# Rotary keys without the fold product: the halves exchanged on VectorE and added on GpSimd

**Trace summary.** One profiled execution on the slowest core, in us unless ns is written; L12 is line 12 of the kernel. 1 busy time (PEld: TensorE's weight loads), 2 busy tenths in 40 slices (PEclk: granted clock), 3 DMA queues, 4 the chain that ended last, 5 costly groups with the idle time before them and its releaser, 6 DMA issues. The chain is left out here.

```text
span 1315.5 us, 25288 instructions
## 1 busy us (share of the span) xinstructions
PE 1250.8 (95%) x8175; PEld 1006.5 (77%) x8194; DVE 935.6 (71%) x2520; ACT 810.6 (62%) x1691; POOL 779.8 (59%) x609
## 2 busy tenths in 40 slices
PE   6999958999999999999999999979999998899998
PEld 5777747899999999999999999767887886444444
DVE  6656646766666666666666666389999998788885
ACT  5633337877777777777777777245545555566665
POOL 5223348878777877877777778134455554344342
PEclk9999989999999999999999999989999999999999
DMA  7527775444444443443444444351211110000000
GB/s 263 201 97 248 232 237 167 139 143 138 134 130 141 142 136 126 147 142 125 142 140 137 130 138 139 104 209 51 72 48 48 48 48 1 9 24 24 21 19 32
DMA packets 109447, 153.76 MB, mean 117 GB/s; under 512 B 8912, under 2 KB 83024, under 8 KB 107344
## 3 DMA queue, kind: packets, MB, share of 16 engines
q1 hardware_dynamic: 109392, 153.05, 36.1%
HBM read 119.46 MB, written 33.55 MB: 116 GB/s over the span
## 5 line engine op out<-in xcount | busy, mean ns | idle before, releaser
L1203 PE MATMUL ps<-wvo,yt 128*128 128x512 f32 x768 | 209.3, 409 | 1.6 <-DVE yt L946 1.6
L878 POOL TENSOR_TENSOR stage<-stage,rinv 128x1024 f32<-128x1024 f32 x64 | 121.3, 1895 | 121.0 <-ACT stage L1054 113.6
L1203 PEld LDWEIGHTS ps<-wvo,yt 128*128 128x128 f32 x768 | 144.2, 188 | 34.5 <-DVE yt L946 2.0
L1046 ACT ACTIVATE stage<-stage,nb 128x257 f32<-128x257 f32 x256 | 127.5, 500 | 54.0 <-DVE nb L960 54.0
L1650 PE MATMUL s_ps<-self_wqkv,s_xnt 128*128 128x512 f32 x576 | 143.8, 404 | 3.1 <-ACT s_xnt L1564 1.8
L861 POOL TENSOR_TENSOR queries_or_context<-cx,queries_or_context 128x1028 fp32r<-128x1028 f32 x63 | 138.1, 2193 | 0.1
L1650 PEld LDWEIGHTS s_ps<-self_wqkv,s_xnt 128*128 128x128 f32 x576 | 107.2, 190 | 30.1 <-ACT self_wqkv L1621 1.8
L1157 PE MATMUL ps<-kvt,qn 128*128 128x256 f32 x768 | 128.4, 289 | 0.9 <-POOL qn L872 0.9
L937 DVE TENSOR_TENSOR pt<-ps,pt 128x512 fp32r<-128x512 f32 x128 | 88.3, 691 | 54.9 <-ACT pt L1073 52.9
L960 DVE CUSTOM_DVE_ANT_0 stage<-ps,stage 128x256 f32<-128x256 f32 x256 | 109.8, 480 | 8.8 <-issue 8.7
L1134 PE MATMUL ps<-queries_or_context,wkvc 128*128 128x258 f32 x768 | 104.3, 286 | 10.6 <-PEq L319 10.6
(11 more groups left out here) (226 smaller groups left out, 3174.0 us busy)
## 6 DMA issues: line engine op xcount, KB each, us to landing
cx<-in_ctxT SPq DMA_DIRECT2D x64, 514.0 KB, 4.2
qn_d<-stage SPq DMA_DIRECT2D x8, 2048.0 KB, 6.4
stage<-qn_d SPq DMA_DIRECT2D x128, 128.0 KB, 2.3
stage<-qr_d SPq DMA_DIRECT2D x128, 128.0 KB, 2.7
stage<-in_Wffn SPq DMA_DIRECT2D x64, 192.0 KB, 2.8
stage<-in_Wffn SPq DMA_DIRECT2D x16, 768.0 KB, 4.7
qr_d<-ln_buf SPq DMA_DIRECT2D x32, 256.0 KB, 4.6
ln_buf<-in_x SPq DMA_DIRECT2D x16, 256.0 KB, 6.0
```

The source lines that it names most:

```text
L878: pool.tensor_tensor(pr[:, u, :, 0:LM], pr[:, u, :, 0:LM], rinv[:, u, :].rearrange("p (a b) -> p a b", b=1).to_broadcast([P, 4, LM]), ALU. ...
L1046: last = act.activation(pr[:, u, g, :], pr[:, u, g, :], ACT.Exp, bias=nb[:, u, g:g + 1], scale=-1.0, accum_out=rsum[:, u, g:g + 1])
L1203: last = pe.matmul(CB, yt[:, ty, b, k, :], wvo[:, a, head(k), :], start=(k + i == 0), stop=(k == H - 1 and i == 2))
```

**Starting point.**

| | before |
|---|---|
| time, median of 3 runs | 1317.64 us (1316.18 to 1318.53) |
| the profiled execution's own time | 1317.35 us |
| its span in the profile | 1315.5 us |
| TensorE busy | 1250.8 us, 95% |
| VectorE busy | 935.6 us, 71% |
| ScalarE busy | 810.6 us, 62% |
| GpSimd busy | 779.8 us, 59% |
| key stage, 570 to 720 us: PE, DVE, ACT, POOL busy | 150.00, 100.45, 112.33, 117.52 us of 150 |

**Task.**

```python
B, Lq, Lk = 64, 32, 257; H, HD = 16, 128; KVC, QC, R = 128, 192, 64
def _rope(x, L):
    half = x.shape[-1] // 2
    x1, x2 = x[..., :half], x[..., half:]
    return concatenate([x1 * cos - x2 * sin, x1 * sin + x2 * cos], axis=-1)
kv_c = kv @ W_kvc
k_rope = _rope(kv_c @ W_kr, lk)
scores = (einsum('bhqd,bkhd->bhqk', q_nope, k_nope) + einsum('bhqr,bkr->bhqk', q_rope, k_rope)) * scale
scores = where(good[:, None], scores, NEG)      # a window of 9 keys that ends at seg_id
attn = softmax(scores)
out = einsum('bhqk,bkhd->bqhd', attn, v).reshape(b, lq, H * HD) @ W_o
```

**Patch.** The fold product and ScalarE's shift of the multiplied keys are gone. VectorE multiplies all 257 columns as before and, in two more instructions of 64 partitions each, writes the same products a second time with the partition halves exchanged. GpSimd adds the two copies, as the first thing in its slot. ScalarE makes the high part of the rotary key from that sum, with the last key's column (whose table is scaled by -0.5 once, at the start) as its bias, and does so behind both copies of the turned probabilities; VectorE makes the low part behind both of its low probabilities. TensorE makes one head of the out-product in the first place of a slot where it made two, and three behind the turned probabilities where it made two.

```diff
@@
-    fold = sb("fold", [P, P])
...
@@ -739,9 +736,8 @@
     kvt = sb("kvt", [P, 2, LK + 1], F32R)
     kv_last = sb("kv_last", [P, 4])
     kvr = sb("kvr", [P, 4, 2, KT, KVC], F32R)
-    kp = sb("kp", [P, LM])
-    kp_last = sb("kp_last", [P, 1])
-    kps = sb("kps", [P, LM])
+    kp = sb("kp", [P, 2, LK])
+    kps = sb("kps", [P, LK])
     krot = sb("krot", [P, LM], F32R)
     krot_lo = sb("krot_lo", [P, LM], F32R)
     qn_l = e.stage[:, 2048:3072].rearrange("p (u n) -> p u n", u=2)
@@ -768,7 +764,7 @@
     qnh_s, qnl_s = sem("queries_high"), sem("queries_low")
     qrh_s, qrl_s = sem("rotary_queries_high"), sem("rotary_queries_low")
     kv_done, kvh_s, kvt_s = sem("kv_done"), sem("kvt_high"), sem("kvt_ready")
-    kr_done, kp_s, kps_s, fold_s = sem("kr_done"), sem("kp_rotated"), sem("kp_shifted"), sem("kp_folded")
+    kr_done, kp_s, kps_s, tk_s = sem("kr_done"), sem("kp_multiplied"), sem("kp_added"), sem("key_table_scaled")
     krh_s, krl_s = sem("rotary_keys_high"), sem("rotary_keys_low")
     kvr_done, kvr_cp = sem("kvr_done"), sem("kvr_copied")
     s_done = sem("scores_done")
@@ -788,7 +784,7 @@
         for s in range(8):
             yield s, 8 * p + s, 2 * p + s // 4, s % 4
 
-    FIRST = {0: 6, 1: 10, 2: 14, 3: 2}
+    FIRST = {0: 7, 1: 11, 2: 15, 3: 3}
     SECOND = {0: 8, 1: 12, 2: 0, 3: 4}
 
     with ExitStack() as pctx:
@@ -873,6 +869,11 @@
                     pool.wait_ge(qrh_s, m + 1)
                     pool.tensor_tensor(qrt[0:R, u, :], qr_l[0:R, u, :], qrt[0:R, u, :].bitcast(F32), ALU.subtract).then_inc(qrl_s, 1)
 
+                def add_keys(n):
+                    pool.wait_ge(kp_s, n + 1)
+                    after(pool, krl_s, n)
+                    pool.tensor_tensor(kps[:], kp[:, 0, :], kp[:, 1, :], ALU.add).then_inc(kps_s, 1)
+
                 def scale_probs(m, u):
                     pool.wait_ge(rinv_s, m + 1)
                     pool.tensor_tensor(pr[:, u, :, 0:LM], pr[:, u, :, 0:LM], rinv[:, u, :].rearrange("p (a b) -> p a b", b=1).to_broadcast([P, 4, LM]),
@@ -883,6 +884,7 @@
                     lastp = isinstance(p, int) and p == PAIRS - 1
                     for s, n, t, j in slots(p):
                         more = not (lastp and s == 7)
+                        add_keys(n)
                         if more:
                             pool.wait_ge(dist_s, n + 2)
                             after(pool, nb_s, n)
@@ -925,12 +927,16 @@
 
                 def rotary_keys(n):
                     dve.wait_ge(kr_done, n + 1)
-                    dve.scalar_tensor_tensor(kp[:], KR[:, 0:LM], KR[:, LM:LK], tk[:, 0:LM], ALU.add, ALU.mult)
-                    dve.scalar_tensor_tensor(kp_last[:], KR[:, LM:LK], -1.0, tk[:, LM:LK], ALU.mult, ALU.mult).then_inc(kp_s, 1)
+                    after(dve, kps_s, n)
+                    dve.scalar_tensor_tensor(kp[:, 0, :], KR[:, 0:LK], KR[:, LM:LK], tk[:], ALU.add, ALU.mult)
+                    for a, b in ((slice(0, R), slice(R, P)), (slice(R, P), slice(0, R))):
+                        last = dve.scalar_tensor_tensor(kp[a, 1, :], KR[b, 0:LK], KR[b, LM:LK], tk[b, :], ALU.add, ALU.mult)
+                    last.then_inc(kp_s, 1)
 
                 def rotary_keys_low(n):
                     dve.wait_ge(krh_s, n + 1)
-                    dve.tensor_tensor(krot_lo[R:P, :], KR[R:P, 0:LM], krot[R:P, :].bitcast(F32), ALU.subtract).then_inc(krl_s, 1)
+                    dve.scalar_tensor_tensor(krot_lo[R:P, :], kps[R:P, 0:LM], kps[R:P, LM:LK], krot[R:P, :].bitcast(F32),
+                                             ALU.add, ALU.subtract).then_inc(krl_s, 1)
 
                 def probs_low(m, k):
                     dve.wait_ge((t0_cp, t1_cp)[k], m + 1)
@@ -989,21 +995,22 @@
                         latent_keys(n, j)
                         if one:
                             inverse(n - 1, 1 - u)
-                        rotary_keys(n)
                         if three:
                             tile, jb = back_tile(t, j)
                             out_low(n - 3, tile, (s // 4 + (0 if j == 3 else 1)) % 2, jb)
+                        rotary_keys(n)
                         if j == 2 and not (isinstance(p, int) and t < 2):
                             residual(t - 2, s // 4, 16 * p)
                         if two:
                             probs_low(n - 2, 0)
+                            probs_low(n - 2, 1)
                         rotary_keys_low(n)
-                        if two:
-                            probs_low(n - 2, 1)
                         weight_sum(p, n, s)
                         masked_scores(n, u)
 
                 window_centres(0)
+                dve.tensor_scalar(tk[:, LM:LK], tk[:, LM:LK], -0.5, None, ALU.mult).then_inc(tk_s, 1)
+                dve.wait_ge(tk_s, 1)
                 dve.memset(krot_lo[0:R, :].bitcast(F32), 0.0)
                 pair(0)
                 with dve.Fori(1, PAIRS - 1) as p:
@@ -1058,13 +1065,10 @@
                     after(act, o_done, n - 3)
                     act.copy(kvr[:, j].rearrange("p a k c -> p (a k c)"), KVT).then_inc(kvr_cp, 1)
 
-                def shifted_keys(n):
-                    act.wait_ge(kp_s, n + 1)
-                    act.activation(kps[:], kp[:], ACT.Identity, bias=kp_last[:, 0:1]).then_inc(kps_s, 1)
-
                 def rotary_keys_high(n):
-                    act.wait_ge(fold_s, n + 1)
-                    act.copy(krot[:], KR[:, 0:LM]).then_inc(krh_s, 1)
+                    act.wait_ge(kps_s, n + 1)
+                    after(act, s_done, 2 * n)
+                    act.activation(krot[:], kps[:, 0:LM], ACT.Identity, bias=kps[:, LM:LK]).then_inc(krh_s, 1)
 
                 def copy_probs(m, k):
                     act.wait_ge((t0_done, t1_done)[k], m + 1)
@@ -1096,12 +1100,10 @@
                         if three:
                             out_high(n - 3, t if j == 3 else t - 1, (s // 4 + (0 if j == 3 else 1)) % 2, (j + 1) % 4)
                         copy_keys(n, j)
-                        shifted_keys(n)
                         if two:
                             copy_probs(n - 2, 0)
+                            copy_probs(n - 2, 1)
                         rotary_keys_high(n)
-                        if two:
-                            copy_probs(n - 2, 1)
                         if more:
                             distance(n + 1, p + (s + 1) // 8, (s + 1) % 8)
                             queries_high(n + 1, loads, (s + 1) % 2)
@@ -1137,7 +1139,7 @@
 
                 def rotary_keys(n):
                     pe.wait_ge(kvh_s, n + 1)
-                    after(pe, krl_s, n)
+                    after(pe, kp_s, n)
                     for i, (a, b) in enumerate(((0, 0), (1, 0), (0, 1))):
                         if b:
                             pe.wait_ge(kvt_s, n + 1)
@@ -1146,7 +1148,10 @@
 
                 def turn_keys(n):
                     after(pe, pt_lo, n - 2)
+                    pe.wait_ge(kvh_s, n + 1)
                     for i in range(2):
+                        if i == 1:
+                            pe.wait_ge(kvt_s, n + 1)
                         for k in range(KT):
                             m = (i * KT + k) * KVC
                             last = pe.transpose(KVT[:, m:m + KVC].bitcast(F32R), kvt[:, i, k * P:(k + 1) * P], identr[:])
@@ -1159,10 +1164,6 @@
                 def latent_scores_wait(n):
                     pe.wait_ge(qnl_s, n + 1)
                     after(pe, nb_s, n)
-
-                def fold_keys(n):
-                    pe.wait_ge(kps_s, n + 1)
-                    pe.matmul(KR[:, 0:LM], fold[:], kps[:], start=True, stop=True).then_inc(fold_s, 1)
 
                 def rotary_scores(u, g):
                     pe.matmul(S[:, g, :], qrt[:, u, g * P:(g + 1) * P], krot[:], start=False, stop=False)
@@ -1215,9 +1216,9 @@
                         two_tiles = s // 4
                         if j == 3:
                             if not (isinstance(p, int) and t < 1):
-                                out_product(t - 1, one_tile, FIRST[j], FIRST[j] + 2)
+                                out_product(t - 1, one_tile, FIRST[j], FIRST[j] + 1)
                         elif not (isinstance(p, int) and t < 2):
-                            out_product(t - 2, two_tiles, FIRST[j], FIRST[j] + 2)
+                            out_product(t - 2, two_tiles, FIRST[j], FIRST[j] + 1)
                         rotary_keys(n)
                         turn_keys(n)
                         latent_scores_wait(n)
@@ -1225,12 +1226,11 @@
                         latent_scores(u, 2)
                         if two:
                             turn_probs(n - 2, u, n + 1)
-                        fold_keys(n)
                         if j >= 2:
                             if not (isinstance(p, int) and t < 1):
-                                out_product(t - 1, one_tile, SECOND[j], SECOND[j] + 2)
+                                out_product(t - 1, one_tile, SECOND[j], SECOND[j] + 3)
```

(14 more changed lines are left out.)

**Forecast.** TensorE set the pace at 10.06 us a batch; without the fold it could do 9.63 (27 us over 64), but GpSimd's loop would bind at about 9.99, leaving 4 to 5 us, less a little at the ends: 1313 us, range 1301 to 1323.

**Effect.** The kernel now needs 4.8% more time.

| | before | after |
|---|---|---|
| time, median | 1317.05 us (1316.18 to 1318.53, 4 runs) | 1381.08 us (1380.05 to 1382.12, 4 runs) |
| ratio to before | | 1.0485, 95% interval 1.0467 to 1.0503 |
| span in the profile | 1315.5 us | 1380.3 us |
| TensorE, VectorE, ScalarE, GpSimd busy | 1250.8, 935.6, 810.6, 779.8 us | 1256.5, 1050.2, 793.3, 823.0 us |

The kernel is 64 us slower. The same stretch as in the table of before, and then the first slots of the key stage (210 to 262 us), tell that TensorE now waits. The columns are the stretch, its length, the busy us (and instructions) of PE, PEld, DVE, ACT and POOL, then the granted clock, the DMA share and GB/s.

A forecast was written before the change was run, and what follows sets the result against it.

The forecast's parts named there:

- VectorE's added multiplications hide before GpSimd is free: VectorE, each batch: its two extra half multiplications end before GpSimd is free, so they add no time.
- The way to be slower that the prediction called the strongest: GpSimd's gap: addition 0.9 us, semaphore 0.15 to ScalarE, gap 2.06, batch 10.2, kernel 1326 us; chance of slower overall 0.25.
- GpSimd's order as a loop: GpSimd's addition, ScalarE's high key, then distance fill the gap before GpSimd's next batch: 1.85 us, about 9.99 us a batch.
- The fold's 0.44 us of TensorE: TensorE, out-products behind the fold: the fold costs about 0.44 us a batch; removing it alone would give 27 us.
- the 9.63 us: TensorE's time per batch without the fold, if it alone set the pace, against 10.06 us before.
- The wait forecast for that place: TensorE ahead of the rotary scores: a new wait of about 0.35 us a batch, as GpSimd's loop is longer.
- 64 equal slots: Whole kernel: one of the 64 batches passes every 10.06 us, so a saving per batch counts 64 times.

**Why the prediction was wrong.**

The prediction was 1313 us (1301 to 1323), a little faster. The kernel took 1381.08 us against 1317.05, 4.85% slower. A slot below is the time of one of the 64 batches, from one start of GpSimd's scaling of the probabilities to the next; the low key is the low part of the rotary key, which VectorE makes (`rotary_keys_low` in the diff). The residual is an addition that VectorE makes in one slot of four.

**The main cause: VectorE's instructions held behind GpSimd's.** The change gives the low key both tensor inputs in SBUF, where one was in PSUM, and moves it to the end of VectorE's queue, beside the start of GpSimd's 1.9 us scaling of the probabilities. Where it starts 0.12 us behind that start it takes 2.06 us in place of 0.48, and TensorE waits for it. 22 of 64 low keys were held, and with them a tensor_scalar of eight columns that makes the window centres and that the change did not touch (3.15 us in place of 0.17, six times): 52.7 us in all. With its first input taken from PSUM (and the low part therefore a wrong number), and its place and order kept, the instruction started just as late, took 0.49 us, and the kernel 1335.3 us. With the low key moved one instruction forward the kernel took 1331.7 us. With the centres made once ahead of the loop it took 1355.7. Where the low key was made to fall into the scaling in nearly every slot, ordinary slots took 11.23 us with both inputs in SBUF and 9.90 with one in PSUM.

The Trainium skill says this in "SBUF — State Buffer", section "SBUF: two separate sides": VectorE and GpSimd share one pair of ports under an exclusive lock, needed by a VectorE instruction in a two-port mode or, against a GpSimd instruction that reads SBUF, with two SBUF inputs, and the side that comes second waits for the whole instruction of the other. By that rule, the traces agree for the low key and the scaling, with the 2.06 us above; that the tensor_scalar of 3.15 us was in a two-port mode no trace shows.

**The step that failed.** The prediction said that VectorE's added multiplications hide before GpSimd is free, and summed durations of undisturbed rows. The multiplications do hide in ordinary slots (the three take 1.48 us and end before GpSimd ends its context subtraction). What it left out is the low key, the next instruction of VectorE on the same path: it has no term in the sum. The diff shows its input change from the PSUM bank to the sum in SBUF, and its place change; it took 2.06 us where 0.48 is ordinary, and slots with it took 11.9 us and more in place of 9.9. The way to be slower that the prediction called the strongest, an addition of 0.9 us and 1326 us in all, was the wrong one: the addition took 0.64 us.

**GpSimd's order as a loop: right, and about right in size.** The prediction said 9.99 us a slot, with 1.85 us between the context subtraction and the scaling. In ordinary slots of the changed kernel those are 1.71 us, GpSimd's addition follows the subtraction without a wait, and the slot takes 9.9 us; with the low key moved forward it takes 9.84. But the loop was not alone. When ScalarE made the distance ahead of the high key, so that GpSimd waited 0.44 us for it in place of 1.1, slots stayed at 9.9 us with the low key's input from PSUM: GpSimd then waited 0.65 us for VectorE's multiplications. So a chain through VectorE and ScalarE is about as long, and this change of GpSimd's order did not give TensorE the 9.63 us that the prediction thought it capable of.

**The fold's 0.44 us of TensorE never came to bear.** It is gone from TensorE's queue, but TensorE waits: in the key stage it is busy for 137 of 150 us where it was busy for all. What the fold cost was not measured by itself. An estimate from the timelines: in an ordinary slot of the changed kernel the first rotary score starts 0.48 us after the last out-product does, where it was 0.23, so 0.25 us of its 9.90 are waiting and 9.65 are left, 0.41 less than the 10.06 of before. The wait forecast for that place was 0.35.

**64 equal slots: wrong.** The sum took every slot at 10.06 us. The first slots have no out-product and took 8.54 us before, by the latency of the rotary key itself, which the change lengthens: in such a slot TensorE waited 1.06 us for the low key before, and 2.54 with the low key moved forward. With nothing but the low key moved forward, the first eight slots took 82.7 us against 73.4 (at a granted clock of TensorE of 0.87 from 210 to 262 us, where it was 1.00), and the whole kernel was still 1.0% slower (1331.7 us). There 21 of the 22 held low keys were gone, and the centres took about 1.0 us in place of 3.15, and still the forecast of a gain fails: 48 later slots gave back 2.3 us only, and the start, the end and the slots around took 17.

**The residual: not seen.** In the kernel before, VectorE ended the residual 0.2 us before TensorE reached the out-products that need it. Now the longer multiplications stand in front of it in VectorE's queue, so it ends 2.9 us after TensorE starts the last rotary key product, where it was 2.1, and TensorE, without the fold, would be there sooner. It waits 0.8 us, once in four slots. With the low key moved forward such a slot takes 10.56 us where its neighbours take 9.84, and four slots 40.1 us against 40.25 before. The same residual is what pushed the low key behind the scaling: with it put ahead of the multiplications, the kernel took 1335.9 us and only two low keys were held.

**What to carry to other kernels.**

When an input of a VectorE instruction moves from PSUM to SBUF, look at what GpSimd runs at that time: with two SBUF inputs the instruction can last as long as GpSimd's tensor_tensor, and here 0.4 us in its start decided between 0.48 and 2.06 us. In the trace, look for one line whose maximum duration is far above its median, and see what GpSimd starts just ahead of it. Count slots by kind: those where the engine that is saved on was not full give nothing back, and a longer latency costs most there.

**What the runs showed of the hardware.**

- A tensor_scalar of 8 columns on VectorE, 0.17 us where it is not held, took 3.15 us when it came into a GpSimd tensor_tensor that was followed by another without a gap, and ended with the second. That is not always so: with the low key moved forward it came into another tensor_tensor (L868), also followed by one without a gap, took 0.97 to 1.02 us and ended with the first. What decides is open.
- The holding goes both ways. Where the low key with both inputs in SBUF starts 0.11 to 0.30 us ahead of the scaling, it takes its 0.48 us, and it is the scaling that lasts longer, 1.94 to 2.13 us in place of 1.90, and ends 1.76 us after the low key in all 29 such slots. With one input in PSUM and a start 0.24 us ahead, the scaling takes 1.90. The first two rows are of the changed kernel, the others of the one with the input from PSUM:

```profile
766.67 0.48 DVE L938 SCALAR_TENSOR_TENSOR krot_lo<-kps,krot 64x256 fp32r<-64x256 f32 x1
766.92 2.00 POOL L879 TENSOR_TENSOR stage<-stage,rinv 128x1024 f32<-128x1024 f32 x1 [1.10 <-ACT stage L1061]
```

```profile
774.20 0.49 DVE L938 SCALAR_TENSOR_TENSOR krot_lo<-ps,kps,krot 64x256 fp32r<-64x256 f32 x1
774.44 1.90 POOL L879 TENSOR_TENSOR stage<-stage,rinv 128x1024 f32<-128x1024 f32 x1 [1.03 <-ACT stage L1061]
```

- Not every instruction of GpSimd held it. The timeline of the kernel before shows the same tensor_scalar at its ordinary length inside a GpSimd tensor_scalar that reads SBUF:

```profile
575.63 1.07 POOL L866 TENSOR_SCALAR stage<-stage 128x256 f32<-128x256 f32 x1
576.19 0.17 DVE L976 TENSOR_SCALAR cseg<-seg_i 128x8 f32 x1
```

  So it was in six of that trace's seven cases; in the seventh it took 0.39 us and ended 0.02 us after GpSimd's instruction.

- A VectorE tensor_reduce of 384 columns in SBUF ran inside the scaling in 0.55 us, and the masked scores (L966), with one input in PSUM and one in SBUF, took at most 0.49 us there as elsewhere.
- GpSimd's addition of 257 columns took 0.64 us, between 0.32 us for 64 columns and 1.30 for 512.
